# Routed experts on 160 gathered tiles of chosen slots in place of all experts on all tokens

## What was changed

The two shared experts stay dense, eight units in all. The router also counts, for each expert, its chosen tokens and gives every (token, expert) choice a slot; an expert's slots are padded to whole tiles of 128, at most 2048*8/128 + 32 = 160 tiles, taken two at a time. `token_list` finds the token of each slot with 128 accumulated matmuls of one-hot matrices made on VectorE. The normed tokens are stored to HBM as rows of 512 float16 values (`h_rows`). For each tile GpSimd issues an indirect DMA that fetches 128 such rows, and PE turns them, runs `gate_up` and `down` with the weights of the tile's expert (all 32 are split and held on chip), and the result goes to HBM (`y_rows`). When all are stored, 128 indirect DMAs bring back 8 results per token, and `combine` weighs and adds them to `X`. Second-layer weights and the transposed context are loaded later than before.

```diff
...
+TILES = TOK * TOP_K // P + E
+TPAIRS = TILES // 2
+BODY = 4
...
+        h_rows = nc.dram_tensor("h_rows", [TOK, 2 * D], F16, kind="Internal").ap()
+        y_rows = nc.dram_tensor("y_rows", [TILES * P, D], F32, kind="Internal").ap()
...
+            def store_y(s, q):
+                sp.wait_ge(y_done, s + 1)
+                sp.dma_start(y_rows[ds(s * 2 * P, 2 * P), :].rearrange("(j p) n -> p j n", j=2),
+                             Y[:, q, :].rearrange("p (j n) -> p j n", j=2)).then_inc(y_stored[q], 16)
...
+            pool.wait_ge(list_ready, 1)
+            pool.wait_ge(h_stored, 64)
+            pool.wait_ge(gate_up_done, UNITS)
+            pool.wait_ge(logits_done, 1)
+            for s in range(TPAIRS):
+                if s >= BODY:
+                    pool.wait_ge(g_turned, s - BODY + 1)
+                for j in range(2):
+                    a = 2 * s + j
+                    nc.gpsimd.indirect_dma_start(
+                        out=G[:, s % BODY, 2 * D * j:2 * D * j + 2 * D], out_offset=None, in_=h_rows,
+                        in_offset=bass.IndirectOffsetOnAxis(ap=token_of[:, a:a + 1], axis=0))\
+                        .then_inc(g_loaded[s % BODY], 16)
+            pool.wait_ge(weights_ready, 1)
+            for q in range(BODY):
+                pool.wait_ge(y_stored[q], 16 * BODIES)
+            for t in range(NT):
+                if t >= 2:
+                    pool.wait_ge(z_used[t % 2], t // 2)
+                for k in range(TOP_K):
+                    nc.gpsimd.indirect_dma_start(
+                        out=TM[:, (t % 2) * TOP_K + k, :], out_offset=None, in_=y_rows,
+                        in_offset=bass.IndirectOffsetOnAxis(ap=slot_of[:, t * TOP_K + k:t * TOP_K + k + 1], axis=0))\
+                        .then_inc(z_loaded[t % 2], 16)
+            inverse_root(5, 0, EARLY)
...
+            def set_hi(m):
+                r = raw[m % RAWS]
+                act.wait_ge(raw_loaded[m % RAWS], 16 * (m // RAWS) + 16)
+                ins = nc.scalar.activation(set_home(m)[0], r, ACT.Copy, scale=WS)
+                if m in POOL_SETS:
+                    ins = nc.scalar.activation(r, r, ACT.Copy, scale=WS)
+                ins.then_inc(raw_hi_done[m % RAWS], 1)
...
+            def tile_turn_hi(s, q):
+                act.wait_ge(g_turned, s + 1)
+                since(act, gu_done, s - 1)
+                nc.scalar.activation(gT[:, q % 2, 0:2 * D], ps16[q % 2], ACT.Copy).then_inc(gt_hi_done, 1)
+            def tile_silu(s, q):
+                act.wait_ge(gu_done, s + 1)
+                since(act, tprod_done, s - 1)
+                nc.scalar.activation(act_s[:, q % 2, 0:2 * P], ps[:, 2 + q % 2, 0:2 * P], ACT.Silu, scale=1.0 / WS)\
+                    .then_inc(tsilu_done, 1)
+            def tile_hidden_hi(s, q):
+                act.wait_ge(tprod_done, s + 1)
+                since(act, dn_done, s - 3)
+                nc.scalar.activation(H_hi[:, q % BODY, 0:2 * P], prod[:, q % 2, 0:2 * P], ACT.Copy)\
+                    .then_inc(th_hi_done, 1)
+            def tile_step(i, q):
+                s = i * BODY + q
+                tile_turn_hi(s, q)
+                if later(i) or q >= 1:
+                    tile_silu(s - 1, q - 1)
+                if later(i) or q >= 2:
+                    act.wait_ge(dn_done, s - 1)
+                    uses = (i if q >= 2 else i - 1)
+                    since(act, y_stored[(q - 2) % BODY], 16 * uses)
+                    nc.scalar.activation(Y[:, (q - 2) % BODY, :], ps[:, 4 + q % 2, :], ACT.Copy).then_inc(y_done, 1)
+                if later(i) or q >= 1:
+                    tile_hidden_hi(s - 1, q - 1)
...
-            def add_down(i, u):
-
-                dve.wait_ge(down_done, i * UNITS + u + 1)
-                e = 2 * i + u // NC
...
-                    tile = (u % NC) * CT + t
-                    of = weight[:, e, tile:tile + 1] if isinstance(i, int) else weight[:, ds(e, 1), tile]
...
+            def token_list():
+                for t in range(NT):
+                    for k in range(TOP_K):
+                        n = t * TOP_K + k
+                        since(dve, ones_used, n - TOP_K + 1)
+                        nc.vector.tensor_scalar(one_b[:, k, :], lanes, b_f[:, n:n + 1], None, ALU.is_equal)
+                        nc.vector.tensor_scalar(one_a[:, k, :], tiles_no, a_f[:, n:n + 1], toks[:, t:t + 1],
+                                                ALU.is_equal, ALU.mult).then_inc(ones_ready, 1)
+                dve.wait_ge(erow_turned, 1)
+                nc.vector.tensor_copy(offs[:, EPAD:EPAD + TILES], ps[0:1, 3, 0:TILES]).then_inc(offs_ready, 1)
+                dve.wait_ge(ones_used, NT * TOP_K)
+                nc.vector.tensor_copy(token_of, ps[:, 1, 0:TILES]).then_inc(list_ready, 1)
...
+            dve.wait_ge(h_stored, 64)
+            group_scores()
+            gated(2)
+            groups_struck()
+            gated(3)
+            groups_kept()
+            greatest()
+            gated(4)
+            struck()
+            gated(5)
+            expert_mask()
+            gated(6)
+            gated(7)
+            add_shared(0)
+            slot_numbers()
+            token_list()
+            add_shared(1)
...
+            def tile_turn_lo(s, q):
+                dve.wait_ge(g_turned, s + 1)
+                since(dve, gu_done, s - 1)
+                nc.vector.tensor_copy(gT[:, q % 2, 2 * D:4 * D], ps16[2 + q % 2]).then_inc(gt_lo_done, 1)
+            def tile_gated(s, q):
+                dve.wait_ge(tsilu_done, s + 1)
+                since(dve, th_hi_done, s - 1)
+                since(dve, th_lo_done, s - 1)
+                nc.vector.scalar_tensor_tensor(prod[:, q % 2, 0:2 * P], ps[:, 2 + q % 2, 2 * P:4 * P], 1.0 / WS,
+                                               act_s[:, q % 2, 0:2 * P], ALU.mult, ALU.mult).then_inc(tprod_done, 1)
+            def tile_hidden_lo(s, q):
+                dve.wait_ge(th_hi_done, s + 1)
+                nc.vector.tensor_tensor(H_lo[:, q % BODY, 0:2 * P], prod[:, q % 2, 0:2 * P],
+                                        H_hi[:, q % BODY, 0:2 * P], ALU.subtract).then_inc(th_lo_done, 1)
...
+            def combine(b):
+                for h in range(2):
+                    dve.wait_ge(z_loaded[h], 16 * TOP_K * (b + 1))
+                for k in range(TOP_K):
+                    for h in range(2):
+                        t = 2 * b + h
+                        if k:
+                            dve.wait_ge(dve_step, step.at - 1)
+                        step.inc(nc.vector.scalar_tensor_tensor(X[:, t, :], TM[:, h * TOP_K + k, :],
+                                                                weight_of[:, t, k:k + 1], X[:, t, :],
+                                                                ALU.mult, ALU.add))
+                step.wait()
+                for h in range(2):
+                    dve.sem_inc(z_used[h], 1)
+                tile_stats(2 * b)
+                return tile_stats(2 * b + 1)
+            dve.wait_ge(weights_ready, 1)
+            dve.wait_ge(added, NC)
+            for b in range(B):
+                last = combine(b)
+                if b in (1, B - 1):
+                    step.inc(last)
+                    step.wait()
+                    moments(*((0, EARLY) if b == 1 else (EARLY, NT)))
+                piece_lo(2 * b)
+                piece_lo(2 * b + 1)
...
+            for n in range(NT * TOP_K):
+                pe.wait_ge(ones_ready, n + 1)
+                last = nc.tensor.matmul(ps[:, 1, 0:TILES], one_b[:, n % TOP_K, :], one_a[:, n % TOP_K, :],
+                                        start=(n == 0), stop=(n == NT * TOP_K - 1)).then_inc(ones_used, 1)
+            down(2)
+            down(3)
...
+            def tile_turn(s, q):
+                pe.wait_ge(g_loaded[q], 32 * ((s - q) // BODY) + 32 if isinstance(s, int) else 8 * (s - q) + 32)
+                since(pe, gt_hi_done, s - 1)
+                since(pe, gt_lo_done, s - 1)
+                for part in range(2):
+                    for k in range(KC):
+                        for j in range(2):
+                            at = k * 2 * P + j * P
+                            src = j * 2 * D + part * D + k * P
+                            last = nc.tensor.transpose(ps16[2 * part + q % 2][:, at:at + P], G[:, q, src:src + P], identh[:, :])
+                last.then_inc(g_turned, 1)
+            def tile_gate_up(s, q, at):
+                pe.wait_ge(gt_hi_done, s + 1)
+                pe.wait_ge(gt_lo_done, s + 1)
+                since(pe, tprod_done, s - 1)
+                for j in range(2):
+                    for which in range(2):
+                        for k in range(KC):
+                            w = ds(at[j] + (which * D + k * P), P)
+                            g = [gT[:, q % 2, (part * KC + k) * 2 * P + j * P:(part * KC + k) * 2 * P + j * P + P]
+                                 for part in range(2)]
```

(227 more changed lines are left out.)

333 lines of the change are left out of this document (200 added, 133 removed).

## What the kernel has to compute

```python
logits = h.astype(jnp.float32) @ gate_w.T
scores = jax.nn.sigmoid(logits)
...  # masked: scores + bias, in the 4 best of 8 groups
tki = jax.lax.top_k(masked, TOPK)[1]                       # 8 of 32
tkw = jnp.take_along_axis(scores, tki, axis=1)
tkw = tkw / (tkw.sum(-1, keepdims=True) + 1e-20) * SCALE
combine = (jax.nn.one_hot(tki, E) * tkw[..., None]).sum(1)
g = jax.nn.silu(jnp.einsum('th,eih->tei', h, w_gate))
u = jnp.einsum('th,eih->tei', h, w_up)
routed = jnp.einsum('tei,ehi->th', g * u * combine[:, :, None], w_down)
shared = jax.nn.silu(h @ sh_gate.T) * (h @ sh_up.T) @ sh_down.T
x = x + jnp.tanh(g_ffn[0]) * (routed + shared)
```

## Baseline

| | |
|---|---|
| measured, median of 3 runs | 1190.97 us |
| profiled execution, from its first to its last instruction | 1189.5 us (span; its own time lies within 1184.6 to 1197.35 us) |
| busy over the span | PE 95%, VectorE 69%, ScalarE 32%, GpSimd 31% |
| PE busy, 120 to 480 us | 360 of 360 us, granted clock 1.00 |
| VectorE busy, 120 to 480 us | 279.6 of 360 us |
| DMA engines' busy share, 120 to 480 us | 0.12 to 0.13 |
| chain that ended last | PE 80%, VectorE 10%, GpSimd 3%, ScalarE 3% |

### Its profile

How to read it: one execution, slowest core, us unless ns; L and a number is a source line. 1 busy time by engine, 2 the same in 40 slices (tenths; PEclk the granted TensorE clock), 3 DMA queues, 4 the chain that set the end, 5 groups by cost and what they waited for, 6 DMA issues and landing times.

```text
span 1189.5 us, 22100 instructions
## 1 busy us (share of the span) xinstructions
PE 1125.5 (95%) x8056; PEld 738.4 (62%) x8056; DVE 815.7 (69%) x1693; ACT 376.7 (32%) x566; POOL 368.9 (31%) x532
## 2 busy tenths in 40 slices
PE   4689999999999999999888999999998999999998
PEld 3355656656656566566555777777766666666665
DVE  7698777777777777777974566666665655555543
ACT  4522222222222222223134454555444222222222
POOL 7323232232332322323513356554456100000000
PEclk9699999999999999999876899999988999999999
DMA  5201111111111110110000000000000000000000
GB/s 209 98 31 44 31 42 43 43 43 29 40 43 43 43 41 32 43 43 14 1 9 1 10 11 10 1 9 9 10 10 1 1 1 19 1 18 0 18 1 18
DMA packets 10946, 33.13 MB, mean 28 GB/s; under 512 B 1680, under 2 KB 1680, under 8 KB 10768
## 3 DMA queue, kind: packets, MB, share of 16 engines
q1 hardware_dynamic: 10896, 32.45, 8.3%
HBM read 28.25 MB, written 2.10 MB: 26 GB/s over the span
## 4 chain that ended last, share of the span: by engine, by line
PE 80%; DVE 10%; POOL 3%; ACT 3%; issue 3%; DMA 1%; SPq 0%; DVEq 0%; POOLq 0%; ACTq 0%
PE ps L1219 22%; PE ps L1220 22%; PE ps L1221 22%; PE ps L1414 3%; PE ps L1411 2%; PE ps L1365 2%; DVE X L935 2%; PE ps L1362 2%; POOL TM L434 2%; PE ps L1389 1%; PE ps L1392 1%; PE ps L1391 1%; ACT sT_hi L607 1%; POOL stage L446 1%; DVE stats L688 1%
## 5 line engine op out<-in xcount | busy, mean ns | idle before, releaser
L404 POOL TENSOR_TENSOR H_lo<-prod,H_hi 128x512 f16<-128x512 f32 x136 | 157.6, 1159 | 379.7 <-DVE H_hi L817 343.6
L935 DVE SCALAR_TENSOR_TENSOR X<-ps,weight,X 128x256 f32<-128x256 f32 x544 | 224.7, 475 | 0.0
L1219 PE MATMUL ps<-hT_hi,ew_hi 128*128 128x512 f16 x544 | 207.8, 382 | 4.7 <-DVE ew_lo L802 4.0
L1220 PE MATMUL ps<-hT_lo,ew_hi 128*128 128x512 f16 x544 | 207.7, 382 | 0.0
L1221 PE MATMUL ps<-hT_hi,ew_lo 128*128 128x512 f16 x544 | 207.5, 381 | 0.0
L541 ACT ACTIVATE act_s<-ps 128x512 f32<-128x512 f32 x136 | 81.1, 597 | 360.7 <-PE ps L1221 360.7
L810 DVE SCALAR_TENSOR_TENSOR prod<-ps,act_s 128x512 f32<-128x512 f32 x136 | 94.0, 691 | 102.3 <-ACT act_s L541 98.1
L1219 PE MATMUL ps<-ew_hi,H_hi 128*128 128x256 f16 x544 | 148.8, 274 | 3.6 <-POOL H_lo L404 3.6
L1220 PE MATMUL ps<-ew_lo,H_hi 128*128 128x256 f16 x544 | 148.9, 274 | 0.0
L1221 PE MATMUL ps<-ew_hi,H_lo 128*128 128x256 f16 x544 | 148.9, 274 | 0.0
L661 ACT ACTIVATE act_s<-ps,cols 128x512 f32<-128x512 f32 x96 | 65.9, 687 | 175.2 <-PE ps L1221 175.0
(11 more groups left out here) (221 smaller groups left out, 2225.6 us busy)
## 6 DMA issues: line engine op xcount, KB each, us to landing
ew_raw<-in_wexp SPq DMA_DIRECT2D x34, 384.0 KB, 3.0
pc_raw<-in_wrest SPq DMA_DIRECT2D x16, 480.0 KB, 3.2
TM<-in_ctx SPq DMA_DIRECT2D x4, 512.0 KB, 8.3
X<-in_x SPq DMA_DIRECT2D x4, 512.0 KB, 9.0
TM<-in_ctxT SPq DMA_DIRECT2D x1, 2048.0 KB, 7.8
out_x<-X SPq DMA_DIRECT2D x4, 512.0 KB, 2.6
qa<-H_hi SPq DMA_DIRECT2D x24, 64.0 KB, 2.0
rows<-in_rows SPq DMA_DIRECT2D x1, 658.0 KB, 4.4
```

What stands on the lines that cost most here:

```text
L404: nc.gpsimd.tensor_tensor(H_lo[:, u % 4, :], prod[:, u % 2, :], H_hi[:, u % 4, :], ALU.subtract)\
L935: last = nc.vector.scalar_tensor_tensor(X[:, tile, :], ps[:, 4 + 2 * (u % 2) + t // 2, (t % 2) * D:(t % 2) * D + D], of, X[:, tile, :], AL ...
L1219: nc.tensor.matmul(o, a_hi, b_hi, start=start, stop=False, **kw)
L1220: nc.tensor.matmul(o, a_hi, b_lo, start=False, stop=False, **kw)
```

## Expected

TensorE bounds the dense expert stage; its replacement has tiles from 160 to 390 us, a 222 us return and 15 us more, so projections start near 625 instead of 602 us: 1215 us, range 1130 to 1300 us.

## Timing with the edit

Run time went up by 10.1%.

The change made the kernel slower: 1311.93 us, median of 4 runs (1306.68 to 1317.58), against 1192.8 us, median of 4 runs (1184.6 to 1197.35). The ratio is 1.101, 95% interval 1.096 to 1.107. The profiled execution took 1317.58 us, with a span of 1315.8 us.

The account below looks back on a forecast made before the run.

Parts of the forecast that it names:

- The work removed: Dense expert stage: the 128 routed units removed were about 495 us of the 540 us before the second layer's projections.
- The return, forecast as 222 us: Fetching and adding results: eight batches of 28 us, issues at 1.2 us each, fetches and additions not overlapping.
- The tiles, forecast as 2.8 us a pair of tiles: Gathered expert stage: 2.4 us of TensorE columns plus ScalarE's passes and hand-offs, 224 us for 80 pairs.
- The start of the tiles, forecast as 160 us: Before the first fetch: router to 95 us, slot numbers to 110 us, then 256 VectorE operations of about 0.18 us.
- The way to a faster kernel that the forecast named, an issue of only 0.8 us,: In the return: cheaper indirect issues shrink it to 170 us, kernel about 1161 us; chance of faster 0.30.

## Afterwards

### Why the prediction was wrong

The direction was right, by the mechanism that it gave, and the size was not: 1215 us and at most 1300 us were forecast, 1311.9 us measured. The second layer began about 98 us later than forecast (722.6 against 625 us): about 54 us of it come from the tiles, 30 us from their late start, 11 us from the return and 2 us from what follows it. The main cause of the slower kernel is that the dense routed work was replaced by stages that wait for one another while TensorE has little or nothing to do. The longest is the return of the results: 232.7 us from the last store to the last addition, with no matmul in it. With its fetches and additions left out the kernel took 1125.9 us, less than the 1186.7 us of the kernel before on the same chip.

**The work removed.** The forecast took away about 495 us of dense units at TensorE's pace. No run tests this term by itself. What the traces show is the sum: with the dense units gone and the new stages in, the second layer began at 722.6 us in place of 602.4 us.

**The return, forecast as 222 us: right.** An issue of an indirect fetch was estimated at 1.2 us and a batch of 16 at 28 us; each issue followed the one before by 1.25 us and a batch took 28.7 us. The mechanism was right, the size of the issue lucky: no row priced one, and 1.2 us was set near the time of another kind of GpSimd operation. That fetches and additions do not overlap was also right: with buffers given back tile by tile the kernel took 1258.7 us, 53 us less. In the Trainium skill, DMA: Bandwidth & Descriptors gives under "Latency and other measured facts" about 1 us for the software path's first byte, which it calls emission overhead of the GpSimd cores. The 0.95 us for which an issue kept GpSimd busy lie close to it; when a first byte moved, no run here shows.

**The tiles, forecast as 2.8 us a pair of tiles: the step that failed.** The forecast took TensorE's columns, 2.4 us, added 0.4 us for ScalarE and hand-offs between engines, and put the choice of each tile's expert at nothing. Measured were 3.43 us a pair and 283.7 us for the stage, against 230 us. What the sum lacked was TensorE's own queue, which has to find each tile's expert: 20 register operations of 46 ns a pair, which stretch three matmuls of 128 columns from 0.17 to 0.24 us, and a stall of 1.5 us ahead of every four pairs where the registers are loaded. With fixed experts in place of registers, TensorE took 2.44 us a pair in the middle of the stage, the stage 220 us and the kernel 1238.3 us, 74 us less. So the columns were sized rightly, and the hand-offs were not the limit. How the saving divides between operations and loads is read from the trace alone (about 30 us are the stalls), and was not settled by a run; and some 10 of the 74 us lie outside the stage, where the two kernels are the same.

**The start of the tiles, forecast as 160 us: 189.5 us.** The list of which token stands in which slot was itself nearly right, 50.5 us against 46 us. Leaving it out moved the start of the tiles to 137.9 us and the kernel to 1266.0 us. The rest came from the work around it. Slot numbers began near 109 us, where 95 us had been forecast: in the chain of waits ScalarE's SiLU of the last shared units, at 101.4 and 106.3 us, stands behind its splits of expert weights. The slot numbers themselves took 19 us in place of 15 us, with VectorE waiting for GpSimd, as the last section shows. And the last two `down` of the shared experts had been put behind the list, which the sum left out: 11 us.

**The way to a faster kernel that the forecast named, an issue of only 0.8 us,** did not come about. A later loss was small: behind the first projections the kernel took 593.2 us against 587.1 us. TensorE's granted clock was 0.50, its level of 1.2 GHz, through the return, in which it did nothing; over the first 77 us of the second layer it was 0.73 on average, against 0.80 in the kernel before, and 1.00 from 800 to 1000 us. Whether that makes the 6 us was not tested.

The list, the tiles and the return stand in series, so what each gives back adds up: with the return overlapped, fixed experts and no list in one kernel it took 1133.4 us, 0.951 of the kernel before, where the single savings of 53, 74 and 46 us foretell 1139 us. That kernel leaves work out, so it is a bound and no design.

### What to carry to other kernels

When sparse work replaces dense work, count the stages that now stand in series, and ask of each which engine paces it: here TensorE's busy time fell by 197 us while the span rose by 126 us. Price what short matmuls with register addresses cost in the queue that issues them, not the columns alone. And a fetch by index costs its issuing engine time of its own (here 1.25 us for 128 rows of 1 KB), so 128 of them are 160 us, unless other work runs beside them.

### What the runs showed of the hardware

Four VectorE operations of 128x128 elements took 1.6 us in place of 0.25 us while GpSimd split weights. Two timelines of the kernel after, VectorE first, then GpSimd:

```profile
121.33 0.23 DVE L1146 TENSOR_SCALAR slot_of<-tops 128x128 int32<-128x128 f32 x1
121.59 1.55 DVE L1148 TENSOR_SCALAR TM<-slot_of 128x128 int32<-128x128 int32 x1
123.06 1.68 DVE L1149 TENSOR_SCALAR TM<-slot_of 128x128 int32<-128x128 int32 x1
124.78 1.56 DVE L1151 CAST TM<-TM 128x128 f32<-128x128 int32 x1
126.26 1.68 DVE L1152 CAST TM<-TM 128x128 f32<-128x128 int32 x1
127.97 0.25 DVE L1161 TENSOR_SCALAR TM<-tgb,TM 128x128 f16<-128x128 f16 x1
```

```profile
121.34 1.71 POOL L490 TENSOR_TENSOR big<-pc_raw,big 128x768 f16<-128x768 f32 x1
123.02 3.24 POOL L490 TENSOR_TENSOR big<-qa,big 128x768 f16<-128x768 f32 x2
126.21 1.64 POOL L490 TENSOR_TENSOR big<-ew_raw,big 128x768 f16<-128x768 f32 x1
```

Each of the four slow operations ends within 0.1 us of the end of a GpSimd operation, which here takes 1.6 to 1.7 us; once GpSimd is through, at 127.85 us, an operation takes 0.25 us. So the four wait for GpSimd to finish and do not merely run slower beside it. The last of them shows it by itself: in the kernel with only the addresses fixed and the line of the register loads put back it starts when GpSimd is through, and takes 0.21 us in place of 1.68 us:

```profile
127.22 0.21 DVE L1152 CAST TM<-TM 128x128 f32<-128x128 int32 x1
```

The Trainium skill, SBUF — State Buffer, says under "Who interferes with whom" that the two engines share a pair of ports as an exclusive lock, which an instruction of VectorE in a two-port mode or one of GpSimd holds to its end, whichever comes first. The trace agrees in the times, 1.55 to 1.68 us against 0.21 to 0.25 us; the mode it does not show.

The reverse showed in the overlapped return: eight issues of an indirect fetch took 1.75 to 2.95 us in place of 0.95 us, one of them 1.83 us at 568.5 us, each beside an operation with which VectorE split weights or the context for the second layer. No run shows it apart from other work, so VectorE as the cause is not shown.
